# Output weights centred on the chip, so that the norms of three stages need no mean

## The chip, the cores and the metric

One Trainium2 chip, one core of it. The metric is the device time of one execution in microseconds (us), the median of several. The engines are TensorE (PE; its weight loads are PEld), VectorE (DVE), ScalarE (ACT), GpSimd (POOL) and SyncE (SP), which issues the transfers.

## The reference

Two transformer layers over 4096 tokens of width E = 128, four blocks in all, each followed by the same residual and norm:

```
x = layernorm(x + attention0(x))      # stage 0: lightning attention, 16 heads of 8, own norm and gate inside
x = layernorm(x + experts0(x))        # stage 1: 32 experts, top 8, and a shared one
x = layernorm(x + attention1(x))      # stage 2: causal linear attention, 16 heads of 64, then @ Wo
x = layernorm(x + x + experts1(x))    # stage 3: 16 experts, top 4, and a shared one
layernorm(x) = (x - mean(x)) / sqrt(var(x) + 1e-5), over the 128 features
```

The output of a norm has mean zero over its features. If the weights that make a block's output are centred too (from each row of the output matrix, its mean over the 128 output features is taken away), then the residual x + y of the stages 1 to 3 has mean zero already, up to rounding.

## The kernel before

**Layout.** Activations stay in SBUF as XT, 128 features on the partitions and 4096 tokens along the free dimension. A stage works through 8 groups of 512 tokens; `main(stage, g, ...)` is a group's work on an engine, cut into units (38 in stage 0, 68 in stage 1, 80 in stage 2, 36 in stage 3). Groups 2 to 5 of a stage run in a hardware loop, the others are written out.

**Stage 1 and 3** (`main13`): experts go in pairs; a pair has four units: gate (TensorE product, silu on ScalarE), up (product, multiplied on VectorE), weight (the routing weights spread by a product, multiplied on VectorE in `weigh`) and down. Products of weights and activations are done in three passes of a high and a low part (`product`, lines 454 to 456). So the hidden tile is split, too: h_hi on ScalarE (L766), h_lo on GpSimd (L1259, two pairs behind, issued at a gate unit after what is hooked there), and `down` of pair s - 3 runs in the unit "down" of pair s. The sum of all down products stays in bank 6. The weights are split into high and low parts in the first group of a stage, by ScalarE and VectorE (L769, L991; L863, L1032 in stage 2).

**Stage 2** (`main2`): units are q products (8), then for each chunk of 128 tokens kv products, transposes of k (kT), masked scores (sc, VectorE's masks L1051), state update products (U, L649), numerators (num) and transposes of y (yT); four banks are used as a ring, and a product waits until the job four before it is read. ScalarE takes relu and exp of q and k (L850, L851) two at a time, VectorE combines them (L1024).

**The tail.** What follows a group's sum is hooked into the units of the next group, on every engine at the same unit: the table TAIL gives, for each stage, the steps in order, each with a number of units after the step before it; `placed` adds them up (and squeezes them if they are too many for the units), and the hook of a unit issues the steps that fall on it ahead of the unit's own work. In the last group of a stage the steps are hooked into the next stage's first group, and after stage 3 they stand alone. The steps of a norm are

- r (VectorE, L1213): residual plus the sum in the bank; wo0 to wo3 ahead of it in stage 2 are the product with Wo (L706),
- mean (TensorE, L715): a 128x128 matrix of 1/128 times r, 512 columns, float32, two passes, into bank T,
- c (VectorE, L1218): r minus T,
- sq (ScalarE, L905), var (TensorE, L670), ve (VectorE, L1221), pow (GpSimd, L1326: var + eps to the power -1/2), bc (TensorE, L676: spread over the partitions), xo (VectorE, L1230: the normed group, to XT or xo).

In stages 0 and 2 the routing of the next stage follows: xt, logit, sig, then parts 0 to 8 on VectorE (`route`: L1114 to L1173, small instructions that each wait for the one before), cwT and cw. Stage 0 has besides, ahead of r, the norm of the attention's own output o (o at L1182, amean L688, ac and so on), which is not touched.

**Queues.** Each engine works strictly in the order in which its instructions were issued; an engine waits for a semaphore with everything behind it. The transfers of the weights are issued by SyncE: stage 1's at the start (lines 436), stage 2's right after the routing selectors, stage 3's when stage 1 is done.

Of the kernel before, what the change touches and what calls it, by code (L numbers as in the profile page):

```python
# [25 lines left out]
ALU = mybir.AluOpType  # L26
# [55 lines left out]
def units2():  # L82
    order = [("q", p) for p in range(PAIRS)] + [("kv", 0), ("kv", 1), ("kT", 0)]
    for c in range(NC):
# [29 lines left out]
     ("an", 0), ("agb", 1), ("aog", 0), ("awo", 2), ("r", 1), ("mean", 3), ("c", 1), ("sq", 0.5), ("var", 2.5),  # L114
# [9 lines left out]
)  # L124
DRAIN = ("h1", "d0", "h2", "d1", "d2")
# [89 lines left out]
def build(nc, a, out):  # L215
    with ExitStack() as ctx:
# [87 lines left out]
        r = sb("r", [P, GROUP])  # L304
        sq = sb("sq", [P, GROUP])
        ogb = sq
        var = sb("var", [P, NC])
        rstd = sb("rstd", [P, NC])
        minus_half = sb("minus_half", [P, NC])
# [30 lines left out]
        d_cst, d_w0, d_sel = sem("constants_loaded"), sem("stage0_weights_loaded"), sem("selectors_loaded")  # L340
        d_w13 = [sem("stage1_weights_loaded"), sem("stage3_weights_loaded")]
        d_w2 = sem("stage2_weights_loaded")
        d_out = sem("output_stored")
        init_pool, ident_ready, sel_ready = sem("pool_init_done"), sem("ident16_ready"), sem("selectors_ready")
        passed_pool, passed_dve = sem("passed_pool"), sem("passed_dve")
# [105 lines left out]
        def _(pe):  # L451
# [228 lines left out]
            def tail(stage, g, par, k):  # L680
                n, rn, i = tails(stage, g), routes(stage, g), stage // 2
                if k == "amean":
                    if isinstance(g, int) and g == 0:
                        pe.wait_ge(d_cst, 16)
                        pe.wait_ge(d_tail, 48)
                    wait(pe, t_cw, g)
                    pe.wait_ge(a_o, g + 1)
                    pe.matmul(T[:, :], mean_w, o, start=True, stop=True).then_inc(a_mean, 1)  # L688
                elif k == "avar":
                    pe.wait_ge(a_sq, g + 1)  # L690
                    variance(a_var)
                elif k == "abc":
                    pe.wait_ge(a_rs, g + 1)
                    spread(a_bc)
                elif k == "awo":
                    pe.wait_ge(a_og, g + 1)
                    pe.matmul(T[:, :], w0[:, 3, :], og, start=True, stop=True).then_inc(a_y, 1)
                elif k in ("d0", "d1", "d2"):
                    down(i, g, NPAIR[i] + 1 - LAG + int(k[1]))
                elif k in ("wo0", "wo1", "wo2", "wo3"):  # L700
                    m = int(k[2])
                    if m == 0:
                        pe.wait_ge(c_yT, g * 8 + 8)
                        pe.wait_ge(c_y, g * NC + NC)
                    for p in range(2 * m, 2 * m + 2):
                        last = pe.matmul(bank[6][:, :], w2o[:, p, :], yT2[:, p, :],  # L706
                                         start=(p == 0), stop=(p == PAIRS - 1))
                    if m == 3:
                        last.then_inc(c_y_out, 1)
                elif k == "mean":  # L710
                    pe.wait_ge(t_r, n + 1)
                    wait(pe, t_xo, n)
                    if stage:
                        wait(pe, t_cw, {1: NG, 2: g + NG, 3: 2 * NG}[stage])
                    pe.matmul(T[:, :], mean_w, r[:, :], start=True, stop=True).then_inc(t_mean, 1)  # L715
                elif k == "var":
                    pe.wait_ge(t_sq, n + 1)
                    variance(t_var)
                elif k == "bc":
                    pe.wait_ge(t_rs, n + 1)  # L720
                    spread(t_bc)
                elif k == "logit":
                    pe.wait_ge(t_xo, n + 1)
                    for c in range(NC):
                        last = pe.matmul(T[:, c * EXPERTS[i]:(c + 1) * EXPERTS[i]], xo[:, c * CH:(c + 1) * CH],
                                         w_route[i][:, :], start=True, stop=True)
                    last.then_inc(t_logit, 1)
                elif k == "cwT":
                    if stage == 0 and isinstance(g, int) and g == 0:
                        pe.wait_ge(ident_ready, 1)  # L730
                    pe.wait_ge(t_cwp, rn + 1)
                    for c in range(NC):
                        last = pe.transpose(T16[0:96, c * CH:(c + 1) * CH], parts[:, c, :, :], ident16[:, :])
                    last.then_inc(t_cwt, 1)
# [5 lines left out]
        def _(act):  # L740
# [80 lines left out]
            def main13(i, g, par, hook):  # L821
                n = NPAIR[i] + 1
                first = isinstance(g, int) and g == 0
                for u, (step, s, _) in enumerate(units_ffn(i)):
# [2 lines left out]
                    hook(u)  # L827
                    if u == 0 and first:
                        act.wait_ge(d_w13[i], 16)
                        if i == 0:  # L830
                            act.wait_ge(a_attn, NG * NC)
                        else:
                            act.wait_ge(c_num, NG * NC * 3)
                        split_weights(i, 0)
                        split_weights(i, 1)
# [60 lines left out]
            def tail(stage, g, par, k):  # L896
# [4 lines left out]
                    act.wait_ge(a_c, g + 1)  # L901
                    act.activation(sq[:, :], r[:, :], ACT.Square).then_inc(a_sq, 1)
                elif k == "sq":
                    act.wait_ge(t_c, n + 1)
                    act.activation(sq[:, :], r[:, :], ACT.Square).then_inc(t_sq, 1)  # L905
                elif k == "sig":
                    act.wait_ge(t_logit, rn + 1)
                    wait(act, t_cwp, rn)
                    act.activation(sg[i][:, :, :, 0:EXPERTS[i] // RG],
                                   T[:, 0:NC * EXPERTS[i]].rearrange("p (c g k) -> p c g k", c=NC, g=RG),  # L910

                                   ACT.Exp if i else ACT.Sigmoid, scale=-1.0 if i else 1.0).then_inc(t_sig, 1)
                elif k == "cw":
                    act.wait_ge(t_cwt, rn + 1)
                    act.activation(CW[:, cols(g)], T16[0:96, 0:GROUP], ACT.Copy).then_inc(t_cw, 1)
# [5 lines left out]
        def _(dve):  # L921
# [55 lines left out]
            def main13(i, g, par, hook):  # L977
# [10 lines left out]
                def split_weights(s):  # L988

                    dve.wait_ge(f_wh[i], s + 1)  # L990
                    dve.tensor_tensor(w_lo[i][:, s, :, :], w_f[i][:, s, :, :], w_hi[i][:, s, :, :].bitcast(F32),  # L991
                                      ALU.subtract).then_inc(f_wl[i], 1)

# [24 lines left out]
            def main2(g, par, hook):  # L1018
# [8 lines left out]
                for u, (step, c, m) in enumerate(UNITS2):  # L1027
# [26 lines left out]
                    elif step == "num":  # L1054
# [23 lines left out]
                        else:  # L1078
# [3 lines left out]
                                last = dve.tensor_tensor(S2[rows, :, w_], S2[rows, :, w_], u2[rows, :, w_], ALU.add)  # L1082
                            last.then_inc(c_add, 1)

            def main(stage, g, par, hook):
                if stage == 0:
                    main0(g, par, hook)
                elif stage == 2:
# [327 lines left out]
```

## Time and profile before

| | |
|---|---|
| median of 3 runs | 1597.8 us (1596.86 to 1599.91) |
| the profiled execution | 1599.8 us |
| its span, first to last instruction | 1598.0 us |
| TensorE busy, 8816 instructions | 1491.2 us |
| VectorE busy, 2358 instructions | 977.9 us |
| ScalarE busy, 1115 instructions | 599.9 us |
| GpSimd busy, 385 instructions | 393.3 us |
| mean granted TensorE clock | 0.976 of full speed |

Stage 0 takes about 368 us of the span, stage 1 about 360, stage 2 about 647 and stage 3 about 223 (by the first product of each). In a timeline, a line has start, duration, engine, line of the kernel, operation, output and inputs, and in brackets how long the engine had been idle and what ended it. A line with "x2" is two instructions of one kind, with the time from the first's start to the last's end. The time of a matmul includes some pipeline, so starts are the better measure of what TensorE's products cost. The granted clock is in parts of full speed (2.4 GHz); 0.50 is 1.2 GHz.

### The profile page before, as it was taken

What the parts mean: (1) busy time and instruction counts of PE and PEld (TensorE: products, weight loads), DVE (VectorE), ACT (ScalarE), POOL (GpSimd) and SP (SyncE); (2) the same over time, 40 slices, a digit from 0 to 9 for tenths busy, and PEclk for the clock granted to TensorE, in tenths of its full rate; (3) what the DMA queues carried; (4) which work ended last, traced back from release to release, by engine and by line L of the source; (5) the groups of instructions that cost most, each with busy time, mean ns of one, the idle gap of its engine ahead of it and who ended that gap; (6) DMA issues with size and microseconds to landing.
All of it is one profiled execution on the core that took longest, in us unless ns stands there. A gap on an engine that the chain in (4) does not pass through costs nothing.

```text
span 1598.0 us, 25811 instructions
## 1 busy us (share of the span) xinstructions
PE 1491.2 (93%) x8816; PEld 1165.8 (73%) x8816; DVE 977.9 (61%) x2358; ACT 599.9 (38%) x1115; POOL 393.3 (25%) x385
## 2 busy tenths in 40 slices
PE   8999899998899999997999989888999999889997
PEld 5666576766577777775978787868787878657775
DVE  4666666666755555555667565747575757475553
ACT  2111110114444444445343434343434343344443
POOL 2211111122455555551000000000000000145654
PEclk9999999999999999999999999999999999899999
DMA  7000000000000000001000000000000000000000
GB/s 270 1 1 1 1 0 0 1 1 0 1 1 1 1 0 0 1 1 45 1 1 1 1 2 1 2 2 1 1 2 1 1 1 1 1 1 14 14 14 14
DMA packets 3938, 16.10 MB, mean 10 GB/s; under 512 B 1544, under 2 KB 1552, under 8 KB 3088
## 3 DMA queue, kind: packets, MB, share of 16 engines
q1 hardware_dynamic: 3824, 14.63, 2.5%
q8 instruction: 65, 1.06, 0.3%
q14 instruction: 49, 0.40, 0.1%
HBM read 12.53 MB, written 2.10 MB: 9 GB/s over the span
## 4 chain that ended last, share of the span: by engine, by line
PE 75%; DVE 14%; issue 6%; ACT 3%; POOL 1%; DVEq 0%; DMA 0%; POOLq 0%; ACTq 0%; SPq 0%
PE bank L454 10%; PE bank L456 10%; PE bank L455 10%; PE bank L517 6%; PE bank L641 5%; PE bank L497 5%; PE bank L649 4%; PE bank L706 4%; PE bank L638 4%; PE bank L567 3%; PE bank L676 2%; PE bank L622 2%; PE bank L656 2%; PE bank L670 2%; PE bank L715 1%
## 5 line engine op out<-in xcount | busy, mean ns | idle before, releaser
L1014 DVE TENSOR_TENSOR ft<-fs,bank 128x512 f32<-128x512 f32 x192 | 132.0, 688 | 182.8 <-PE bank L456 175.7
L1259 POOL TENSOR_TENSOR h_lo<-y_or_h,h_hi 128x512 fp32r<-128x512 f32 x144 | 185.8, 1293 | 198.9 <-ACT h_hi L766 198.9
L840 ACT ACTIVATE fs<-bank 128x512 f32<-128x512 f32 x208 | 124.5, 598 | 261.7 <-PE bank L456 261.7
L454 PE MATMUL bank<-x_hi,w_hi 128*128 128x512 f32 x480 | 209.6, 437 | 7.1 <-issue 3.0
L456 PE MATMUL bank<-x_hi,w_lo 128*128 128x512 f32 x480 | 191.7, 399 | 0.0
L455 PE MATMUL bank<-x_lo,w_hi 128*128 128x512 f32 x480 | 190.7, 397 | 0.0
L641 PE MATMUL bank<-v,probs 128*128 128x65 f32 x1024 | 142.3, 262 | 0.0
L1326 POOL TENSOR_TENSOR rstd<-var,minus_half 128x4 f32<-128x4 f32 x32 | 32.5, 1017 | 427.1 <-DVE var L1221 427.1
L641 PEld LDWEIGHTS bank<-v,probs 128*128 128x128 f32 x1024 | 134.7, 192 | 0.0
L850 ACT ACTIVATE fs<-bank 128x512 f32<-128x512 f32 x128 | 78.7, 615 | 143.5 <-PE bank L456 142.9
L517 PE MATMUL bank<-probs,arena 128*128 128x128 f32 x1024 | 123.5, 276 | 0.7 <-DVE probs L960 0.7
L497 PE MATMUL bank<-arena 128*128 128x512 f32 x256 | 118.7, 597 | 1.7 <-DVE arena L952 1.7
L517 PEld LDWEIGHTS bank<-probs,arena 128*128 128x128 f32 x1024 | 118.2, 192 | 1.6 <-DVE probs L960 1.6
L454 PE MATMUL bank<-h_hi,w_hi 128*128 128x512 f32 x208 | 115.0, 553 | 3.4 <-POOL h_lo L1259 3.4
L454 PEld LDWEIGHTS bank<-x_hi,w_hi 128*128 128x128 f32 x480 | 92.3, 192 | 34.9 <-issue 15.2
L638 PE MATMUL bank<-S,arena 128*128 128x130 f32 x512 | 111.5, 299 | 0.0
L455 PEld LDWEIGHTS bank<-x_lo,w_hi 128*128 128x128 f32 x480 | 91.9, 191 | 26.9 <-issue 7.9
L881 ACT ACTIVATE u<-bank 128x390 f32<-128x390 f32 (+1 forms) x96 | 42.9, 461 | 174.6 <-PE bank L649 173.9
L456 PEld LDWEIGHTS bank<-x_hi,w_lo 128*128 128x128 f32 x480 | 91.5, 191 | 21.6
L1259 POOL TENSOR_TENSOR h_lo<-arena,h_hi 128x512 fp32r<-128x512 f32 x64 | 82.9, 1295 | 85.8 <-ACT h_hi L766 85.8
L960 DVE TENSOR_TENSOR probs<-bank,cst 128x512 f32<-128x512 f32 x128 | 87.1, 689 | 26.8 <-PE bank L497 24.1
L649 PE MATMUL bank<-v,cst 128*128 128x130 f32 x512 | 74.8, 302 | 28.7 <-DVE probs L1051 28.7
(157 smaller groups left out, 2881.8 us busy)
## 6 DMA issues: line engine op xcount, KB each, us to landing
w_ffn<-in_w SPq DMA_DIRECT2D x1, 3264.0 KB, 22.4
XT<-in_x SPq DMA_DIRECT2D x1, 2048.0 KB, 11.0
out<-XT SPq DMA_DIRECT2D x8, 256.0 KB, 2.0
w_ffn<-in_w SPq DMA_DIRECT2D x1, 1728.0 KB, 7.1
w<-in_w SPq DMA_DIRECT2D x1, 1536.0 KB, 7.8
w<-in_sel SPq DMA_DIRECT2D x1, 1152.0 KB, 15.6
cst<-in_cst SPq DMA_DIRECT2D x1, 1024.0 KB, 6.6
w2o<-in_w2o SPq DMA_DIRECT2D x1, 512.0 KB, 7.7
```

What stands on the lines that cost most here:

```text
L454: pe.matmul(out_, w, x, start=start, stop=False)
L455: pe.matmul(out_, w, x_rest, start=False, stop=False)
L456: return pe.matmul(out_, w_rest, x, start=False, stop=stop)
L497: pe.matmul(bank[m][:, :], kz[:, m, c * CH:(c + 1) * CH], qbd[:, c, :, :], start=True, stop=True).then_inc(a_score, 1)
L517: last = pe.matmul(oc, vpad[:, c % 2, h, :], probs[:, c % 2, h, :], start=False, stop=(h == H0 - 1))
L638: pe.matmul(bank[4 + m][:, o_:o_ + 2 * W], q2[:, p, c * CH:(c + 1) * CH], S2[:, p, :], start=True, stop=False)
L641: last = pe.matmul(bank[4 + m][:, o_ + h * W:o_ + (h + 1) * W], probs[:, c % 2, 2 * p + h, :], v2[:, c % 2, 2 * p + h, :], start=False, st ...
L649: last = pe.matmul(b[:, o_:o_ + 2 * W], k2[:, c % 2, p * P:(p + 1) * P], v2[:, c % 2, 2 * p:2 * p + 2, :], start=True, stop=True)
L840: act.activation(fs[:, s % 2, :], bank[s % 2][:, :], ACT.Silu).then_inc(f_s[i], 1)
L960: dve.tensor_tensor(probs[:, c % 2, 4 * m:4 * m + 4, :], bank[m][:, :].rearrange("p (h t) -> p h t", h=4), mask0[:, 4 * m:4 * m + 4, :], A ...
L1014: dve.tensor_tensor(dst, fs[:, s % 2, :], bank[2 + s % 2][:, :], ALU.mult).then_inc(f_t[i], 1)
L1259: pool.tensor_tensor(h_lo[:, s % 3, :], fh[s % 3], h_hi[:, s % 3, :].bitcast(F32), ALU.subtract).then_inc(f_hl[i], 1)
```

## The change

It centres the output weights once, on VectorE, in `centre`: the sum over the 128 output features, times 1/128, subtracted in place. This is done three times: for stage 1's down weights (17 pairs with the shared expert, 2176 elements a partition) ahead of everything in stage 0's last group; for Wo (8 blocks, 1024 elements) ahead of stage 1's second group; for stage 3's down weights (9 pairs, 1152 elements) ahead of stage 2's last group. The steps mean and c are taken out of the tails of the stages 1 to 3, with their numbers of units; the square then waits for r, and the waits for bank T that the mean product had go to var. Stage 0's tail is as it was. Waits for `centred` are added where the weights are first used.

```diff
-    (("h1", 2), ("d0", 6), ("h2", 0), ("d1", 1), ("d2", 2), ("r", 3), ("mean", 0.5), ("c", 1), ("sq", 1),
+    (("h1", 2), ("d0", 6), ("h2", 0), ("d1", 1), ("d2", 2), ("r", 3), ("sq", 1),
      ("var", 2), ("ve", 0), ("pow", 1.5), ("bc", 5), ("xo", 0)),
-    (("wo0", 1.5), ("wo1", 6), ("wo2", 2), ("wo3", 2.5), ("r", 0), ("mean", 2), ("c", 2), ("sq", 0),
+    (("wo0", 1.5), ("wo1", 6), ("wo2", 2), ("wo3", 2.5), ("r", 0), ("sq", 0),
      ("var", 3.5), ("ve", 1), ("pow", 0.5), ("bc", 2), ("xo", 1), ("xt", 0), ("logit", 2), ("sig", 0.5), (0, 1),
      (1, 11), (2, 1.5), (3, 2), (4, 3), (5, 2), (6, 3), (7, 2), (8, 5), ("cwT", 6), ("cw", 0)),
-    (("h1", 0), ("d0", 2), ("h2", 2), ("d1", 1.5), ("d2", 2.5), ("r", 2), ("mean", 1), ("c", 5), ("sq", 3),
+    (("h1", 0), ("d0", 2), ("h2", 2), ("d1", 1.5), ("d2", 2.5), ("r", 2), ("sq", 3),
      ("var", 3.5), ("ve", 0.5), ("pow", 0), ("bc", 4), ("xo", 0)),
...
                     if m == 0:
+                        if isinstance(g, int) and g == 0:
+                            pe.wait_ge(centred, 2)
                         pe.wait_ge(c_yT, g * 8 + 8)
...
                 elif k == "mean":
                     pe.wait_ge(t_r, n + 1)
                     wait(pe, t_xo, n)
-                    if stage:
-                        wait(pe, t_cw, {1: NG, 2: g + NG, 3: 2 * NG}[stage])
                     pe.matmul(T[:, :], mean_w, r[:, :], start=True, stop=True).then_inc(t_mean, 1)
                 elif k == "var":
+                    if stage:
+                        wait(pe, t_xo, n)
+                        wait(pe, t_cw, {1: NG, 2: g + NG, 3: 2 * NG}[stage])
                     pe.wait_ge(t_sq, n + 1)
...
                         act.wait_ge(d_w13[i], 16)
+                        act.wait_ge(centred, 1 if i == 0 else 3)
...
                 elif k == "sq":
-                    act.wait_ge(t_c, n + 1)
+                    if stage:
+                        act.wait_ge(t_r, n + 1)
+                    else:
+                        act.wait_ge(t_c, n + 1)
...
                     dve.wait_ge(f_wh[i], s + 1)
+                    if s == 0:
+                        dve.wait_ge(centred, 1 + 2 * i)
...
+            def centre(w, n, done):
+
+                mean = w_mean[:, 0:n]
+                dve.tensor_reduce(mean, w, AX.X, ALU.add).then_inc(centre_step, 1)
+                dve.wait_ge(centre_step, 2 * done + 1)
+                dve.tensor_scalar(mean, mean, 1.0 / E, None, ALU.mult).then_inc(centre_step, 1)
+                dve.wait_ge(centre_step, 2 * done + 2)
+                dve.tensor_tensor(w, w, mean[:, :, None].to_broadcast([P, n, E]), ALU.subtract).then_inc(centred, 1)
+
             def main(stage, g, par, hook):
+                if stage == 1 and isinstance(g, int) and g == 1:
+                    dve.wait_ge(d_w2, 64)
+                    centre(w2o[:, :, :], PAIRS, 1)
+                elif stage % 2 == 0 and isinstance(g, int) and g == NG - 1:
+                    i = stage // 2
+                    dve.wait_ge(d_w13[i], 16)
+                    centre(w_f[i][:, :, 2, :], NPAIR[i] + 1, 2 * i)
```

## Rows read from the trace of the kernel before

**Rows 1.** The page: busy time of each engine, and the chain by engine.

```profile
PE 1491.2 (93%) x8816; PEld 1165.8 (73%) x8816; DVE 977.9 (61%) x2358; ACT 599.9 (38%) x1115; POOL 393.3 (25%) x385
...
PE 75%; DVE 14%; issue 6%; ACT 3%; POOL 1%; DVEq 0%; DMA 0%; POOLq 0%; ACTq 0%; SPq 0%
```

**Rows 2.** Busy time and granted clock of stretches; columns in the line that begins "core 0".

```profile
core 0: us, PE busy (x) PEld busy (x) DVE busy (x) ACT busy (x) POOL busy (x), PEclk, DMA share, GB/s
...
1448.90:1472.20 23.30, 23.30 (x108) 17.55 (x107) 13.10 (x21) 11.06 (x21) 13.74 (x11) 1.00 0.03 12
735.90:740.90 5.00, 4.99 (x10) 3.28 (x11) 1.04 (x2) 1.59 (x4) 0.00 (x0) 0.50 0.00 0
860.35:863.76 3.41, 3.41 (x19) 3.41 (x18) 1.53 (x6) 2.04 (x5) 0.00 (x0) 0.50 0.00 0
1109.50:1112.90 3.40, 3.34 (x15) 3.35 (x16) 2.81 (x9) 0.83 (x2) 0.00 (x0) 0.50 0.00 0
1348.70:1352.10 3.40, 3.38 (x30) 3.39 (x31) 2.93 (x8) 2.19 (x5) 0.00 (x0) 1.00 0.00 0
```

**Rows 3.** Timeline (start us, us, engine line): TensorE at a mean product, stage 1.

```profile
604.91 1.02 PE L715 MATMUL bank<-r,cst 128*128 128x512 f32 x2
605.76 0.38 PE L567 MATMUL bank<-CW,sel 96*128 x1
```

**Rows 4.** Timeline: the start of stage 0's last group.

```profile
320.55 0.68 DVE L1182 COPY arena<-bank 128x512 f32<-128x512 f32 x1
...
321.38 1.10 PE L688 MATMUL bank<-arena,cst 128*128 128x512 f32 x2 [0.35 <-DVE arena L1182]
```

**Rows 5.** Duration of VectorE instructions by line, ns: min/median/max.

```profile
L1160 DVE TENSOR_REDUCE wsum<-cw x16: 285/286/288, 80.7 to 1413.3; 128x4 f32<-128x128 f32 x16
...
L1024 DVE SCALAR_TENSOR_TENSOR arena<-ft,fs x64: 686/693/694, 731.6 to 1304.6; 128x512 f32<-128x512 f32 x64
...
L1157 DVE TENSOR_TENSOR mr<-mr,ch x16: 277/284/1352, 80.0 to 1412.6; 128x128 f32<-128x128 f32 x16
```

**Rows 6.** Timeline: the start of stage 2's first group.

```profile
735.91 2.07 PE L715 MATMUL bank<-r,cst 128*128 128x512 f32 x2 [5.50 <-DVE r L1213]
...
739.30 0.60 ACT L850 ACTIVATE fs<-bank 128x512 f32<-128x512 f32 x1 [4.25 <-PE bank L456]
```

**Rows 7.** Timeline: a group of stage 2, second and third chunk.

```profile
1091.31 2.06 PE L649 MATMUL bank<-v,cst 128*128 128x130 f32 x16
...
1092.83 0.17 DVE L1123 TENSOR_TENSOR gs<-top 128x16 f32<-128x16 f32 x1
...
1105.28 1.35 DVE L1157 TENSOR_TENSOR mr<-mr,ch 128x128 f32<-128x128 f32 x1
...
1109.56 3.67 PE L649 MATMUL bank<-v,cst 128*128 128x130 f32 x16 [4.01 <-DVE probs L1051]
```

**Rows 8.** Timeline: a group of stage 3, from the fourth pair to the spread.

```profile
1453.08 0.40 PE L454 MATMUL bank<-x_hi,w_hi 128*128 128x512 f32 x1
...
1453.78 0.39 PE L567 MATMUL bank<-CW,sel 96*128 x1
...
1454.57 1.30 POOL L1259 TENSOR_TENSOR h_lo<-arena,h_hi 128x512 fp32r<-128x512 f32 x1 [1.01 <-ACT h_hi L766]
...
1456.10 0.95 PE L670 MATMUL bank<-cst,sq 128*128 128x1 f32 x8
...
1456.89 1.29 POOL L1259 TENSOR_TENSOR h_lo<-y_or_h,h_hi 128x512 fp32r<-128x512 f32 x1 [1.02 <-ACT h_hi L766]
...
1458.15 1.00 POOL L1326 TENSOR_TENSOR rstd<-var,minus_half 128x4 f32<-128x4 f32 x1
...
1459.43 1.06 PE L676 MATMUL bank<-cst,rstd 128*128 128x128 f32 x8
```

**Rows 9.** Timeline: the spread in stage 3's first group.

```profile
1391.57 2.07 PE L676 MATMUL bank<-cst,rstd 128*128 128x128 f32 x8 [2.62 <-POOL rstd L1326]
```

**Rows 10.** Timeline: the end of the kernel.

```profile
1586.83 0.69 DVE L1213 SCALAR_TENSOR_TENSOR r<-XT,bank 128x512 f32<-128x512 f32 x1 [4.55 <-PE bank L456]
...
1589.45 0.63 ACT L905 ACTIVATE sq<-r 128x512 f32<-128x512 f32 x1 [6.46 <-DVE r L1218]
```

More of the change, by code:

```diff
@@ L306, in build @@
         ogb = sq
+        w_mean = sb("w_mean", [P, NPAIR[0] + 1])
         var = sb("var", [P, NC])
@@ L342, in build @@
         d_w2 = sem("stage2_weights_loaded")
+        centre_step = sem("centring_step")
+        centred = sem("output_weights_centred")
         d_out = sem("output_stored")
```

## The prediction

> **What bounds the kernel now.** I began with the page's first part and its chain. TensorE is busy for 93% of the span, and 75% of the chain that ended last is TensorE's, against 14% for VectorE [rows 1]. So a TensorE instruction that goes is time, and a VectorE one is time only where TensorE waits for it. The table of windows then shows the stages apart: a group of 512 tokens in stage 3 takes 23.30 us with TensorE busy for all of it at full clock [rows 2], and stage 1 looks the same around its mean product [rows 3]. Stages 0 and 2 are mixed. In stage 2 VectorE holds TensorE up once in each group, and behind such a hole the granted clock is at its lower level (0.50, 1.2 GHz) for a while [rows 2].
>
> **What goes.** 24 mean products (8 groups in each of stages 1 to 3). Each is two passes: from its start at 604.91 to the next product at 605.76 are 0.86 us [rows 3]. 24 subtractions of 0.69 us go from VectorE too, but count only where TensorE waits. In VectorE's queue nothing else becomes earlier by itself: the steps of the tail are tied to units of the next group's work, and with the two entries gone all later ones move 1.5 units up in stage 1, 4 in stage 2 and 6 in stage 3. I went through the queues by that new placement.
>
> **Stage 1, seven groups that overlap a stage 1 group.** New places: r at unit 14, the square at 15, var at 17, pow at 18, bc at 23. The square is done 0.7 us after r, two products before var. Between the end of the fourth pair's gate product (unit 16) and bc lie var and the products of units 17 to 22, some 4.1 us; GpSimd needs 3.9 for the hidden rest and pow (worked out below). It fits by a hair. Gain 7 x 0.87 = **6.1**.
>
> **The end of stage 1 in stage 2's first group.** TensorE stands 5.50 us at the mean, because r waits behind weight splitting on VectorE and the mean stands ahead of the next q product. ScalarE gets its next bank only at 739.30, after 4.25 us without work [rows 6], as what follows the hole runs at half clock [rows 2]. Without the mean, q3 has a free bank and runs at once, and ScalarE takes it without that wait. From there ScalarE sets the pace, so its 4.25 us are the gain, and xo no longer stands ahead of the copies of transposed keys: **4.5** (3 to 5.5).
>
> **Stage 2, seven groups.** The square now stands at the unit of r, ahead of ScalarE's next relu and exp, which costs what the mean gives: I find the numerator product 0.2 us earlier. Next, routing parts 1 and 2 (an estimate of 2.8 us from 1092.83 on [rows 7], eight small instructions with their waits at 0.35 each) move from behind the second chunk's masks to among them. TensorE's update products at 1091.31 waited for nothing [rows 7]; now they wait twice, 2.0 us in all. Parts 6 and 7 stood ahead of the third chunk's masks (1105.28 on) and cost TensorE a 4.0 us hole up to 1109.56, and 3.67 instead of 2.06 us for the 16 products behind it [rows 7], since the clock was at half. They move 4 units up and overlap the products better, but part 8 (five instructions, 1.9 us by the rate of the other parts) comes between the first and the second mask: holes of 0.7 and 1.9 us. Together a group ends 1.1 us earlier if the clock holds, 0.6 later if it falls. Of two holes of 1.9 us in this stage one was followed by the lower clock (from 860.35 on) and one was not (1348.70) [rows 2]. In the three groups outside the loop the hole is half as long and there is less to win. Bounds for all seven: 7 x -1.1 = -8 and 7 x +1.0 = +7; I take a gain of **1**, in the middle, as the clock decides it.
> One instruction of part 6 took 1352 ns instead of 284 in some groups (L1157, [rows 5]), with GpSimd's x_lo beside it. The Trainium skill (SBUF — State Buffer, section "SBUF: two separate sides") says that a VectorE operation with two SBUF inputs and a GpSimd one that reads SBUF lock each other out for a whole instruction. By the row alone, two groups would win 1.07 us each as part 6 leaves that unit; by the rule the state addition that takes its place there pays the same, and nothing is won. The sum above holds nothing for it.
>
> **The end of stage 2 in stage 3's first group.** The chain r, mean, c, square, var, pow ends in bc at 1391.57, after a hole of 2.62 us, and bc runs 2.07 us [rows 9] where it takes 1.06 at full clock [rows 8]. Without mean and c the chain is 1.9 us shorter (as at the end, below), which leaves 0.6 of the hole: 2.0; the mean's slot 0.86; and bc at full clock 1.0. **4** (1 to 5, as part 0 then stands ahead of a product that the pairs need).
>
> **Stage 3, seven groups.** The mean gives 0.86. But look at how pow gets its turn: GpSimd works in order, and pow stands behind the hidden rest h_lo that is issued at the last gate product. Now h_lo starts at 1456.89 and ends at 1458.18, pow runs 1458.15 to 1459.15, bc starts at 1459.43, though var had been done at 1457.05 [rows 8]. It just fits, since var, begun at 1456.10, and a further pair stand between. In the new placement pow is at unit 17 behind the h_lo of unit 16, and bc at 21. h_lo starts 1.49 us after the gate product ends (1453.08 to 1454.57), takes 1.3, pow 1.0, and 0.1 to start bc: 3.9 us [rows 8]. TensorE has between them up 0.70 (1453.08 to 1453.78), weight 0.23 (a third of that, being one pass of three), down 0.70, gate 0.70: 2.33. Hole 1.55 us. The square, now at unit 13, comes behind ScalarE's h_hi and is 0.3 late for var at 16. So each group is 1.55 + 0.3 - 0.86 = 1.0 us longer: **-7**. Bounds: +6 if pow slips ahead, -19 if each hole also drops the clock (1.7 us more a group).
>
> **The end.** Nothing covers the last tail. r ends at 1587.51 and the square starts at 1589.45 [rows 10]; it now starts 0.08 after r: **1.9**.
>
> **What is added.** Three centrings on VectorE: a reduction, a tiny scaling and a subtraction. A reduction of 128 elements takes 0.286 us, an operation with two SBUF inputs of 512 takes 0.69 [rows 5]; the slope between them is 1.06 ns an element, so 17 x 128 = 2176 elements take 2.45 us each way. With 0.17 for so small an operation as the scaling (L1123, [rows 7]) and about as much for each of two waits: 5.4 us. Its place is ahead of everything in stage 0's last group. There VectorE copies o at 320.55, right behind the state's update, the attention mean waits for it until 321.38 [rows 4], and TensorE has one product, the one before it, to do. Behind the centring on VectorE stand o's copy, q's and k's activation products: everything. So 5.4 is all on the path. The hole of 5.5 [rows 6] was followed by 5.0 us at half clock [rows 2], 2.5 lost; behind the 4.0 hole 1.6 were lost. I take 2.0: **-7.4** (-5.4 to -8). The wo centring (1024 elements, 2.8 us, up to 1.3 more where h_lo runs beside it) starts stage 1's second group: TensorE has both pairs of banks to fill, 4.7 us, so 0 (-1). The last (1152 elements, 3.1 us) starts stage 2's last group, where the first combination is wanted only two q products and two wo products later: 0 (-1). The new waits on `centred` at the heads of stages 1, 2 and 3 are met long before; the ones moved from mean to var also.
>
> **Sum.** 6.1 + 4.5 + 1 + 4 + 1.9 - 7 - 7.4 = 3.1 us less. The profiled execution took 1599.8 (span 1598.0 and 1.8 around it), so 1596.7 by its own time. The median of the three runs is 1597.8, 2.0 lower: **1594.7**.
>
> **Rivals.** (1) Clean removal: the hole in stage 3 does not come, for instance because ScalarE or GpSimd is earlier than I think. Stage 3 then gives 7 x 0.86 = 6 instead of -7: 1581.7. For it: zero holes in stage 3 now. Against: pow follows h_lo back to back [rows 8]. Chance 0.2. (2) Slower: the GpSimd queue in front of bc in stage 3, in place of the removed mean, with the clock following. Each hole of 1.55 us drops the clock and costs a further 1.7 us, 12 in seven groups: 1606.7. It decides where the holes are as long as the 1.9 us ones of stage 2, of which one in two was followed by the lower clock [rows 2]; mine are 0.35 shorter, and a ScalarE or GpSimd step that comes late by so much is enough. The Trainium skill (TensorE: Matmul & The Clock Gate, section "What's actually happening") has the throttled state as the default that activity releases, which would make every hole a danger; the trace shows it for the long ones only. Chance 0.2. (3) Stage 2's new waits drop the clock every time: 7 x 1.7 less the gain, 1603; chance 0.1. That the centring doesn't do what it says is hardly possible: each condition asks for a plain integer group and so holds once, outside the loops. The forecast keeps 0.5, by itself 1588 to 1601.
>
> **How the numbers follow.** 0.2%, or 3.2 us, is about what a measurement of this kernel can tell. Faster by more: the 0.2 of rival 1 and half of the forecast, 0.45, as its point lies on the bound. Within: the other half of it and the mild ends of rival 3, 0.28. Slower: 0.27. The range runs from rival 1 to rival 2, 1582 to 1606: half of either is left out.
>
> **What would show it.** VectorE: three reductions near 320, 430 and 1294, of about 2.4, 1.2 and 1.35 us. A TensorE hole near 321 of 5.5 us, with 0.50 behind it. In stage 3 bc (L676 before) waiting for pow about 1.5 us in each group, group length 24.3 instead of 23.3. Stage 1's groups 0.87 us shorter. In stage 2 two waits for masks at the second chunk, two at the third. I am wrong if stage 3's groups get shorter, or if the hole at 321 is much under 5 us.

## The result: 0.3% slower, and the profile after

The changed kernel takes 1602.16 us (median of 6 runs, 1601.49 to 1603.24), the kernel before 1597.12 in the same comparison (6 runs, 1594.33 to 1599.91): a ratio of 1.0031, 95% interval 1.0019 to 1.0044, or 5.0 us more where 3.1 less were forecast. The two profiled executions, 1601.57 and 1599.8, lie only 1.8 apart: the one of before lay 2.7 above its kernel's median, the one of after 0.6 below. What the traces can explain step by step is therefore 1.8 us, and the other 3.2 are the scatter of single executions.

The page of after: TensorE's busy time fell by 11.2 us and VectorE's by 8.3 against [rows 1], and the span still grew by 1.8.

```profile
PE 1480.0 (93%) x8768; PEld 1153.9 (72%) x8768; DVE 969.6 (61%) x2343; ACT 597.1 (37%) x1115; POOL 393.8 (25%) x385
...
PE 60%; DVE 10%; issue 5%; ACT 3%; POOL 2%; DVEq 0%; POOLq 0%; ACTq 0%
```

To see where, I took the start of the residual r (L1213 before, L1241 after), which stands in each of the 32 tails, in both traces. The fourth column is how much later the changed kernel is; its steps from row to row are the terms of my sum. A stage's last r closes its seventh tail, so the seven tails of a stage end at group 7.

```
tail of              before    after   after - before   the forecast for the step
stage 0, group 5     288.12   287.81      -0.31
stage 0, group 7     381.16   388.73      +7.57          +7.4  first centring
stage 1, group 7     735.18   737.76      +2.58          -6.1  stage 1
stage 2, group 0     819.75   818.69      -1.06          -4.5  end of stage 1
stage 2, group 7    1384.00  1380.82      -3.18          -1    stage 2
stage 3, group 0    1424.85  1420.00      -4.85          -4    end of stage 2
stage 3, group 7    1586.83  1590.64      +3.81          +7    stage 3
end of the span     1598.0   1599.8       +1.8           -1.9  end
```

**First centring**, timeline of after (start us, us, engine, line). The reduction and the subtraction of 2176 elements take 2.42 each, the scaling 0.18. TensorE's hole is 5.35, and its granted clock is at the lower level behind it, as the window below shows.

```profile
320.24 2.42 DVE L1100 TENSOR_REDUCE w_mean<-w_ffn 128x17 f32<-128x2176 f32 x1
...
322.90 2.42 DVE L1104 TENSOR_TENSOR w_ffn<-w_ffn,w_mean 128x2176 f32<-128x2176 f32 x1
325.25 0.68 DVE L1210 COPY arena<-bank 128x512 f32<-128x512 f32 x1
...
326.08 2.05 PE L691 MATMUL bank<-arena,cst 128*128 128x512 f32 x2 [5.35 <-DVE arena L1210]
```

Windows of after: the 5 us from 323.7, a group of stage 1 and one of stage 3 (r to r). Stage 1's group (from the tail of its third group to the next) lasts 40.99 where it lasted 41.73, TensorE busy throughout. Stage 3's lasts 24.6 where it lasted 23.3 [rows 2], 1.5 us of it idle, at full clock (1.00).

```profile
core 0: us, PE busy (x) PEld busy (x) DVE busy (x) ACT busy (x) POOL busy (x), PEclk, DMA share, GB/s
...
323.70:328.70 5.00, 2.62 (x3) 1.18 (x4) 3.37 (x4) 0.00 (x0) 1.26 (x1) 0.50 0.00 0
526.15:567.14 40.99, 40.99 (x187) 30.90 (x186) 22.68 (x37) 20.15 (x36) 24.18 (x20) 1.00 0.00 1
1469.10:1493.70 24.60, 23.09 (x107) 16.96 (x106) 12.39 (x22) 11.09 (x20) 13.72 (x11) 1.00 0.03 12
```

**Stage 3**, timeline of after. The answer to [rows 8]: h_lo is issued 1.49 after the gate product, takes 1.28, pow starts behind it and takes 1.01, and bc waits 1.31 us for it (its start is 1.71 behind its predecessor's instead of 0.23, so 1.48 lost). There is a second, small hole that before did not have: the down product waits 0.20 for the first h_lo.

```profile
1495.34 1.29 POOL L1287 TENSOR_TENSOR h_lo<-y_or_h,h_hi 128x512 fp32r<-128x512 f32 x1 [3.79 <-ACT h_hi L772]
...
1496.68 0.62 ACT L915 ACTIVATE sq<-r 128x512 f32<-128x512 f32 x1
1496.75 0.49 PE L457 MATMUL bank<-h_hi,w_hi 128*128 128x512 f32 x1 [0.20 <-POOL h_lo L1287]
...
1500.63 1.28 POOL L1287 TENSOR_TENSOR h_lo<-arena,h_hi 128x512 fp32r<-128x512 f32 x1 [2.39 <-ACT h_hi L772]
...
1501.87 1.01 POOL L1354 TENSOR_TENSOR rstd<-var,minus_half 128x4 f32<-128x4 f32 x1
...
1502.93 1.16 PE L679 MATMUL bank<-cst,rstd 128*128 128x128 f32 x8 [1.31 <-POOL rstd L1354]
```

**The passages between stages and the end**, timeline of after. At the end of stage 1 TensorE now stands 2.64 us at var, for the square, where it stood 5.50 at the mean [rows 6]. At the end of stage 2 bc waits 1.17 instead of 2.62 [rows 9], but still runs 2.08 us, and behind it TensorE stands 3.40 at the first routing product L570 whose operand VectorE brings late, where the kernel before stood 1.88 (its rows are the second fence). At the end the square follows r after 0.72 instead of 2.62 [rows 10].

```profile
739.28 1.08 PE L673 MATMUL bank<-cst,sq 128*128 128x1 f32 x8 [2.64 <-ACT sq L915]
...
1385.56 2.08 PE L679 MATMUL bank<-cst,rstd 128*128 128x128 f32 x8 [1.17 <-POOL rstd L1354]
...
1396.16 0.61 PE L570 MATMUL bank<-CW,sel 96*128 96x512 bf16 x1 [3.40 <-DVE arena L995]
...
1405.44 0.39 PE L570 MATMUL bank<-CW,sel 96*128 96x512 bf16 x1 [1.67 <-DVE y_or_h L995]
...
1409.49 0.39 PE L570 MATMUL bank<-CW,sel 96*128 96x512 bf16 x1 [1.57 <-DVE arena L995]
...
1590.64 0.69 DVE L1241 SCALAR_TENSOR_TENSOR r<-XT,bank 128x512 f32<-128x512 f32 x1 [4.57 <-PE bank L459]
1591.36 0.63 ACT L915 ACTIVATE sq<-r 128x512 f32<-128x512 f32 x1 [4.58 <-DVE r L1241]
```

```profile
1401.28 0.39 PE L567 MATMUL bank<-CW,sel 96*128 96x512 bf16 x1 [1.88 <-DVE arena L985]
...
1404.34 0.39 PE L567 MATMUL bank<-CW,sel 96*128 96x512 bf16 x1 [0.58 <-DVE y_or_h L985]
...
1410.29 0.61 PE L567 MATMUL bank<-CW,sel 96*128 96x512 bf16 x1 [3.47 <-DVE y_or_h L985]
```

### The profile page after: what moved, and what is told of

The parts are those of the page before. It is cut to its first block, busy times and chain, and to the rows that moved or that the text cites. A ratio compares the mean times of both kernels' runs of the same rounds, so it can differ in the third digit from the quotient of the medians.

```text
span 1599.8 us, 25673 instructions
## 1 busy us (share of the span) xinstructions
PE 1480.0 (93%) x8768; PEld 1153.9 (72%) x8768; DVE 969.6 (61%) x2343; ACT 597.1 (37%) x1115; POOL 393.8 (25%) x385
## 4 chain that ended last, share of the span: by engine, by line
PE 60%; DVE 10%; issue 5%; ACT 3%; POOL 2%; DVEq 0%; POOLq 0%; ACTq 0%
PE bank L457 10%; PE bank L459 10%; PE bank L458 10%; PE bank L644 6%; PE bank L641 4%; PE bank L711 4%; PE bank L652 3%; PE bank L570 2%; PE bank L659 2%; PE bank L679 2%; DVE probs L1063 2%; PE bank L614 1%; PE bank L625 1%; DVE S L1094 1%; POOL h_lo L1287 1%
## 6 DMA issues: line engine op xcount, KB each, us to landing
w_ffn<-in_w SPq DMA_DIRECT2D x1, 3264.0 KB, 23.3
XT<-in_x SPq DMA_DIRECT2D x1, 2048.0 KB, 11.5
```

## The experiments

The theory that they start from: removing the mean product pays, and two things eat it, namely that all later steps of a tail moved up with it, and the first centring. The kernel before was 1598.27, 1597.76 and 1597.80 us in the three comparisons; I give each ratio to it, its 95% interval, and differences by the medians.

**1. All steps at their old places.** Only the numbers of units of the square change, so that every later step stands where it stood.

```diff
-("r", 3), ("sq", 1),      -("r", 0), ("sq", 0),      -("r", 2), ("sq", 3),
+("r", 3), ("sq", 2.5),    +("r", 0), ("sq", 4),      +("r", 2), ("sq", 9),
```

> The change, but with the units of the two steps taken out given to the square, so that the square, var, pow and bc stand where they stood before. My theory: the change loses in stage 3 because pow falls behind the hidden rest on GpSimd and bc waits 1.3 us for it; with the old places a stage 3 group takes 22.5 us (24.6 in the change), stage 1's groups 40.86, and the whole some 14.7 us less in stage 3, 0.8 in stage 1 and up to 5 in stage 2: about 1583, 14 below the kernel before. Rival: the loss comes from the removal itself (TensorE's slots next to the mean were partly shadows of one another), then stage 3's groups stay above 23.3 and the whole above 1597.

1580.75 us, ratio 0.9896 (0.9882 to 0.9911): 21.4 less than the changed kernel and 17.5 less than before. Stage 1's groups take 40.87, stage 3's 22.94, and stage 2 gains 8.7 between its first and its seventh tail, where the changed kernel gained 0.7; up to the eighth tail it is 9.4 and 2.1. The expected 1583 came close by two misses that cancel: against the changed kernel's trace stage 3 is 11.9 us shorter, not 14.7, and stage 2 is 7.3 shorter, not up to 5. The removal itself pays; with the new places it does not.

**2. Old places in stage 3 alone.**

```diff
-("r", 2), ("sq", 3),
+("r", 2), ("sq", 9),
```

> The change with the old places in stage 3 alone. My theory: stage 3's seven groups go from 24.6 to 22.5 us, 14.7 less than the change, 1587.5. Rival (the groups are limited by something else that the mean hid): less than half of it, above 1595.

1591.63 us, ratio 0.9961 (0.9948 to 0.9973): 10.5 less than the changed kernel, between the 14.7 expected and the rival's 7 at most. bc waits for nothing, so the hole went as expected; but the groups take 22.94, not 22.5. Its timeline shows why: the second product of this fence, down's first, stands 0.20 us for h_lo and starts 0.58 behind the routing product L570.

```profile
1490.87 1.28 POOL L1287 TENSOR_TENSOR h_lo<-y_or_h,h_hi 128x512 fp32r<-128x512 f32 x1 [3.79 <-ACT h_hi L772]
...
1491.70 0.39 PE L570 MATMUL bank<-CW,sel 96*128 x1
...
1492.28 0.49 PE L457 MATMUL bank<-h_hi,w_hi 128*128 128x512 f32 x1 [0.20 <-POOL h_lo L1287]
```

h_lo is ready 1.28 us after its start, whatever TensorE does. In the other pairs down's first product starts 0.02 to 0.05 behind the routing product, and its second 0.46 behind it; here the second comes 0.92 behind, so 0.45 is lost. In the kernel before the mean product filled that time. Only 23.35 - 22.94 = 0.41 of its 0.86 us comes back; the rest has turned into waiting.

**3. Stage 3's broadcast later.** The square stays at its new place; bc moves from 4 to 8 units behind pow.

```diff
-     ("var", 3.5), ("ve", 0.5), ("pow", 0), ("bc", 4), ("xo", 0)),
+     ("var", 3.5), ("ve", 0.5), ("pow", 0), ("bc", 8), ("xo", 0)),
```

> The changed kernel with the broadcast of stage 3's rstd 8 units behind its last power instead of 4; all other steps as in the changed kernel. Theory (the square three units nearer left rstd late, and TensorE waits for it ahead of the broadcast, 1.3 us in each group): the hole ahead of L679 is gone, the groups of stage 3 take 23.0 to 23.2 instead of 24.6, and the time is some 11 us less, 1591. Rival (the hole stands for GpSimd's queue and only moves to the next instruction that waits for it, xo or h_hi): groups of 24 or more, 1600 to 1602.

1591.61 us, ratio 0.9956 (0.9943 to 0.9969): 10.5 less than the changed kernel, the same as experiment 2 and as expected. Groups take 23.03. (The square stands six units nearer to r than before, not three as the expectation has it.) pow still stands behind h_lo; bc now comes 0.9 us after it has ended, and GpSimd's order costs nothing:

```profile
1496.85 1.29 POOL L1287 TENSOR_TENSOR h_lo<-arena,h_hi 128x512 fp32r<-128x512 f32 x1 [2.39 <-ACT h_hi L772]
1498.10 1.01 POOL L1354 TENSOR_TENSOR rstd<-var,minus_half 128x4 f32<-128x4 f32 x1
...
1500.00 1.05 PE L679 MATMUL bank<-cst,rstd 128*128 128x128 f32 x8
```

**4. Old places in stage 2 alone** (the other two as in the changed kernel).

```diff
-("r", 0), ("sq", 0),
+("r", 0), ("sq", 4),
```

> The changed kernel with the steps of stage 2 alone at their old places, those of stages 1 and 3 at the new ones. Theory (8 of the 11 us between the changed kernel and the one before by all places lie in the parts and steps of stage 2 that came 4 units earlier): stage 2 gains some 8 us more, 1594. Rival (what stage 2 gained with all places kept came from where the clock fell in one execution): less than 3 us under the changed kernel, 1599 or more.

1594.64 us, ratio 0.9982 (0.9971 to 0.9993): 7.5 less than the changed kernel, as expected; 12 runs, so not one lucky execution. So the places cost 10.5 us in stage 3 and 7.5 in stage 2; with 21.4 for all three, some 3 are left for stage 1 and for what the parts do to each other. Which of the moved steps costs stage 2 its 7.5 was not taken apart.

**5. A small first centring.** Only one of the 17 pairs of stage 1's down weights is centred; the other 16 are left as they are, so this kernel leaves out nearly all of stage 1's mean.

```diff
-                    centre(w_f[i][:, :, 2, :], NPAIR[i] + 1, 2 * i)
+                    centre(w_f[i][:, 0:(1 if i == 0 else NPAIR[i] + 1), 2, :], 1 if i == 0 else NPAIR[i] + 1, 2 * i)
```

> The change with the first centring cut to one of its 17 pairs (16 pairs of stage 1's down weights stay uncentred, so stage 1's norm is left without its mean). VectorE's three instructions then take some 0.9 us instead of 5.2. My theory: the whole 5.2 us stood on the path and cost a clock drop besides, 7.9 in all; 7 less than the change, 1595, and no half clock near 324. Rival: part of it was hidden, 4 us less or fewer.

1595.61 us, ratio 0.9986 (0.9977 to 0.9994): 6.5 less than the changed kernel. The tail of stage 0's seventh group is 0.59 late instead of 6.89, and the granted clock stays at 1.00 there. The first centring's price is near the forecast, hole and clock together.

**6. The three centrings alone**, put into the kernel before. Mean and subtraction stay; on weights that are centred already they compute a mean that is zero but for rounding.

```diff
+                if stage == 1 and isinstance(g, int) and g == 1:
+                    dve.wait_ge(d_w2, 64)
+                    centre(w2o[:, :, :], PAIRS, 1)
+                elif stage % 2 == 0 and isinstance(g, int) and g == NG - 1:
...
```

> The kernel before with the three centrings added and nothing removed (the means are computed and subtracted as before). My theory: the first costs 7.9 us, the other two nothing, as VectorE has slack there: 1605, 8 above the kernel before. Rival: the other two cost up to 3 us each, 1608 to 1611.

1602.7 us, ratio 1.0030 (1.0019 to 1.0041): 4.4 more than before, not 8. The trace is 7.95 late at stage 1's first tail and still 8.2 at stage 2's second; the Wo centring cost nothing to speak of. Between stage 2's second and seventh tail 5.1 of it come back: the mean granted clock there is 0.97 instead of 0.96, which by the traces' own clock records is 20.5 us at the lower level instead of 30.7. The last centring costs nothing either (3.06 late before and after).

**7. The first centring in six pieces**, with all places kept. Pieces of three pairs stand in groups 0, 1, 6 and 7 of stage 0, behind the mask of the state update.

```diff
+ PIECES = ((0, 3), (1, 0), (1, 3), (NG - 2, 0), (NG - 2, 3), (NG - 1, 0))
...
+                        if isinstance(g, int) and (g, c) in PIECES:
+                            s0 = 3 * PIECES.index((g, c))
+                            n_ = min(3, NPAIR[0] + 1 - s0)
...
+                            centre(w_f[0][:, s0:s0 + n_, 2, :], n_)
```

> The kernel with all steps at their old places (e1_places_kept), and the first centring cut into six pieces of three pairs (the last of two), each put into VectorE's idle time behind the mask of the state update in the groups 0, 1, 6 and 7 of stage 0, with the scaling folded into the subtraction. Theory (the first centring holds TensorE for 5 us and costs some 2 us of clock in the stretch behind it, because the last group of stage 0 waits for VectorE): no hole of its own is left near 320 us, and the time is 7 us under e1_places_kept, 1573.5 to 1574.5. Rival (VectorE is late for the work that follows each piece, six times over 0.5 to 1 us): over 1578, with new waits on VectorE in groups 0, 1, 6 and 7.

1584.34 us (5 runs, 1578.03 to 1586.47), ratio 0.9899 (0.9883 to 0.9915): 3.6 more than experiment 1 by the medians, where 7 less were expected. The ratios of the two (0.9899 and 0.9896) are not apart, so what is shown is that the 7 did not come. The rival's number came, but not by its mechanism. In stage 0 the pieces cost nothing: the seventh tail comes 6.2 us earlier than in experiment 1, and stage 1 keeps that (6.5 at its last tail). Stage 2 and its end then lose 12. The profiled execution is the slowest of the five, with a mean granted clock of 0.973 over the whole; the fastest, 1578.03, had 0.978. The windows of the two over stage 2, experiment 1 ahead, then this one, show a lower mean clock (PEclk) in every stretch, though TensorE is idle for less time in all (52.5 us against 57.3 in these 655):

```profile
735.00:900.00 165.00, 153.79 (x1173) 133.18 (x1173) 104.65 (x244) 75.78 (x152) 5.16 (x5) 0.99 0.00 1
900.00:1065.00 165.00, 147.10 (x1123) 127.31 (x1124) 103.00 (x281) 63.69 (x128) 5.89 (x6) 0.97 0.01 2
1065.00:1225.00 160.00, 147.78 (x1121) 129.31 (x1118) 101.83 (x279) 62.93 (x127) 5.92 (x6) 0.97 0.00 1
1225.00:1390.00 165.00, 149.01 (x1143) 128.59 (x1142) 112.30 (x309) 62.13 (x121) 11.48 (x11) 0.97 0.01 1
```

```profile
735.00:900.00 165.00, 156.74 (x1200) 136.43 (x1199) 101.95 (x239) 70.84 (x141) 6.16 (x6) 0.98 0.00 1
900.00:1065.00 165.00, 147.25 (x1073) 127.14 (x1071) 100.08 (x275) 63.21 (x127) 4.75 (x5) 0.93 0.01 1
1065.00:1225.00 160.00, 146.94 (x1114) 128.85 (x1115) 101.65 (x279) 61.16 (x123) 5.78 (x6) 0.96 0.00 1
1225.00:1390.00 165.00, 151.55 (x1146) 131.59 (x1145) 108.56 (x287) 61.58 (x122) 9.86 (x10) 0.96 0.00 1
```

By these mean clocks TensorE spends an estimated 56 us at the lower level where it was 33. Half of the difference, 11.5, is about what was lost.

**8. The first pair cast earlier** (experiment 7, and in stage 3 ScalarE casts pair 0's hidden values ahead of the third silu).

```diff
+                    if i == 1 and s == 2:
+                        split_hidden(i, g, 0)
...
-                    if s >= 2:
+                    if s >= 2 and not (i == 1 and s == 2):
```

> The kernel of e5_spread, and in stage 3 ScalarE casts the first pair's hidden values ahead of the third silu. Theory (the mean product of stage 3 stood in the shadow of the first h_lo, so that without it TensorE waits there instead, and 0.4 of its 0.86 us in each group is not gained): the groups of stage 3 take 22.5 instead of 22.9 and the time is 2.8 to 3 us under e5_spread. Rival (the third silu is then late for its own pair and TensorE waits there as long): no difference from e5_spread, or slower by 1 to 3 us.

1583.99 us (1577.64 to 1585.16), 0.35 less than experiment 7, which the scatter of either does not resolve. The trace says more: the 0.20 us hole is gone and stage 3's groups take 22.67 instead of 22.93. So the wait for h_lo is real, but the routing product ahead of down now starts 0.43 us behind its predecessor instead of 0.23, and some 0.2 us of the 0.45 stays lost there.

**9 to 12. A later start.** In four kernels SyncE's first transfer waits for GpSimd's clearing of v: experiment 7, experiment 1, the changed kernel and the kernel before.

```diff
+            sp.wait_ge(init_s2, 2)
             sp.dma_start(x_flat[:, 0:GROUP], a["x"][:, 0:GROUP]).then_inc(d_x0, 16)
```

> The kernel of e5_spread, and SyncE's first transfer waits until GpSimd has set v, which moves the whole kernel some 2.4 us later and changes nothing else. Theory (what e5_spread lost again in stage 2, 27 us more at half clock than the kernel with all places kept, hangs on when its waits arrive, not on what the pieces do): stage 2 takes another time than in e5_spread, by more than 2 us, and the median is not e5_spread's plus 2.4, but anything from 5 less to 5 more. Rival (the pieces of the centring cost it): e5_spread's stage 2 again within 1 us, and the time 2.4 us over it, 1586.5.

1586.69 us, 2.35 more than experiment 7.

> The kernel of e1_places_kept with the same shift of some 2.4 us. If the shift alone decides where the clock falls in stage 2, its stage 2 differs from e1_places_kept's by more than 2 us, and the median lies between 1580 and 1588. Rival: e1_places_kept's plus 2.4, 1583.

1584.33 us, 3.6 more than experiment 1; stage 2 within 0.1 us of it.

> The changed kernel with the same shift of some 2.4 us. Theory (the five us by which it is slower are the steps' places and the first centring, and the clock in stage 2 adds or takes a few us more by chance of arrival): between 1600 and 1607. If its loss were all a matter of arrival, it would fall to 1597 or less.

1605.34 us, ratio 1.0045 (1.0032 to 1.0057), 3.2 more than the changed kernel.

> The kernel before with the same shift of some 2.4 us. If arrival decides where the clock falls, its stage 2 differs from the kernel before's by more than 2 us, and the median is not the one before plus 2.4, but from 1595 to 1604; the rival says 1600 and the same stage 2.

1599.82 us, ratio 1.0016 (1.0007 to 1.0026), 2.0 more than before.

The medians come out 2.0 to 3.6 later, roughly the 2.4 of the rival; the first tails moved by 1.3 to 2.7 us in the traces, less than the 2.4 expected in three of them. The single executions tell something else: from stage 1's last tail to stage 3's first, experiment 9's is 3.6 us shorter than experiment 7's, 10's equal to experiment 1's, 11's 1.3 and 12's 2.4 shorter than those of after and before: more than the 2 us that the theory asked for in two of the four. So one execution's stage 2 can differ by that much without any step moved, but the start does not account for the loss of experiment 7. Nor does one kernel keep to one time: experiment 10's six executions are four of 1582.8 to 1585.0 at a mean clock of 0.980 or 0.981, and two of 1589.2 and 1589.6 at 0.974. That this loss hangs on when stage 0 hands over to what follows, as the 5.1 us that came back in experiment 6 suggest from the other side, was not shown; its cause stays open.

## Why the prediction was wrong

The forecast named the right places, but most of its sizes were too kind. Its gains were 17.5 against 14.4 of losses; in the profiled pair the gains are 14.4 and the losses 16.5 (0.3 comes back from an earlier start). The steps that failed most are two: the end of stage 2, where the sum priced the hole at bc and not the waits behind it, and stage 3, where the removed mean product was counted at its full 0.86 us. Step by step, in the profiled pair:

- **First centring**, -7.4: measured -7.9 in the two traces, -6.5 in the medians of experiment 5, and -4.4 in experiment 6, where stage 2 gave some of it back. The duration was worked out as 2.45 each way and is 2.42; the hole was 5.35 for 5.4 forecast. Wo and last centring: 0, as said.
- **Stage 1**, +6.1: measured +5.0. "It fits by a hair" held, and no hole came. But its six whole groups became 0.79 shorter on average, not 0.87; with the old places (experiment 1) it is 0.90. The seventh mean, at the border to stage 2, gave nothing in this execution and 0.7 in experiment 1's (and in experiment 4's, where stage 1 has the new places). The new places cost 0.11 us a group.
- **End of stage 1**, +4.5: measured +3.6. TensorE does not go on at once when the mean is gone: var waits 2.64 us for the square instead. That the next wait is the square's was left out. ScalarE's wait of 4.25 is gone, as said.
- **Stage 2**, +1: measured +2.1, and 0.7 against the trace of experiment 12, the kernel before started later, so part of the agreement is luck of the execution. The forecast's middle was also not one: it works out 0.6 us a group for the bad case and then bounds it with 1.0. The waits came as forecast (0.64 and 1.00 at the second chunk for 2.0, 0.19 and 2.07 at the third for 0.7 and 1.9), but together they are 3.9 us, where one hole was 4.01. Over the seven groups TensorE is idle for 45.8 us instead of 43.3, at a mean clock of 0.98 instead of 0.97: the clock did not eat the gain. What the forecast did not have is that the places cost this stage 7.5 us in the medians (experiment 4).
- **End of stage 2**, +4: measured +1.7, the largest miss, and 0.7 against experiment 12. The hole at bc shrank by 1.45, to 1.17 and not 0.6, and bc kept running at half clock, 2.08 us; its 1.0 was not won. What failed is that the sum holds nothing for what stands behind bc, though its range of 1 to 5 named such a wait: the three longest waits for routing products there are 3.40, 1.67 and 1.57, together 6.64, where the kernel before has 1.88, 0.58 and 3.47, together 5.93. The changed kernel's other traces have this step within 0.2 us (39.2 to 39.4 from r to r, for 40.9 before), so it is not one execution's chance.
- **Stage 3**, -7: measured -8.7. The hole before bc was forecast at 1.55 and is 1.48. The 0.3 for a square too late for var did not come: var starts 0.24 behind the product ahead of it. What failed is "The mean gives 0.86": it gives 0.41, as experiments 2 and 3 show, because h_lo of the first pair was hidden behind it. I had looked for what waits behind the moved steps, not for what the removed product was covering. These terms make 1.07 a group, and the loop's groups are 1.27 longer; 0.1 of the rest is bc's own 1.16 instead of 1.05, the other 0.1 stands in experiment 3 too. Rival 2 had this place and said the clock would follow; it did not (1.00 over the group).
- **End**, +1.9: measured +2.0.

Together the steps came out 4.9 us worse than summed: from 3.1 less to 1.8 more. The further 3.2 up to the 5.0 of the medians is that the forecast moved both kernels by the same 2.0 from execution to median, while before's execution lay 2.7 above its median and after's 0.6 below. A sum of 3 us out of terms of up to 7 could not carry a chance of 0.45 for faster.

The clean removal of rival 1 (1581.7) exists: experiment 1, with all steps kept in place, takes 1580.75 and has the lowest median of all versions here. That the number is rival 1's is luck: rival 1 had 6 us from stage 3 and 1 from stage 2, and experiment 1's trace has 3.3 and 9.4.

In stage 2, part 6's long instruction is gone: L1157 took 1352 ns in two groups [rows 5], and of its 16 counterparts in the changed kernel none is over 285. But it has only moved. The cast at the head of part 8 (L1197) now stands beside x_lo in seven groups of stage 2 and takes 0.86 to 0.98 us there, against a shortest of 215 ns:

```profile
L1185 DVE TENSOR_TENSOR mr<-mr,ch x16: 279/280/285, 79.7 to 1407.8; 128x128 f32<-128x128 f32 x16
...
L1197 DVE CAST parts<-cw x16: 215/544/980, 83.8 to 1410.7; 128x128 bf16<-128x128 f32 x16
...
1104.75 1.27 POOL L1281 TENSOR_TENSOR x_lo<-XT,x_hi 128x512 fp32r<-128x512 f32 x1 [29.47 <-ACT x_hi L762]
...
1105.24 0.86 DVE L1197 CAST parts<-cw 128x128 bf16<-128x128 f32 x1
```

The Trainium skill (SBUF — State Buffer, section "SBUF: two separate sides") states that a VectorE operation with two SBUF inputs and a GpSimd one that reads SBUF lock each other out for a whole instruction. From it I had taken that the state addition in part 6's old place would pay the same. It did not, since it ended at 1102.24 and x_lo began at 1104.75; the cast, which has one input, paid instead. That the comparison and x_lo hold each other up is borne out by the rows at the very end of this document.

## What to carry to other kernels

When a product is taken out of a queue, ask what it was covering, in the trace, at the instruction behind it: only what is left after that operand's own arrival is won. Where the order of work is written by units, take a step out and give its units to the next one, so that nothing else moves; then move one step at a time. Here that alone is 21.4 us, more than the whole change is worth. And where several large terms of both signs cancel, the forecast's sign deserves little trust, whatever the care in each term.

## What was not expected of the hardware

Which of two instructions that shut each other out is held up is settled by less than 50 ns. In one group of stage 2, experiment 1 starts VectorE's comparison 0.01 us ahead of GpSimd's x_lo. The comparison takes 0.28, x_lo 1.39 instead of some 1.27, and the next VectorE instruction 1.12 instead of 0.29:

```profile
930.64 0.28 DVE L1185 TENSOR_TENSOR mr<-mr,ch 128x128 f32<-128x128 f32 x1
930.65 1.39 POOL L1281 TENSOR_TENSOR x_lo<-XT,x_hi 128x512 fp32r<-128x512 f32 x1 [25.31 <-ACT x_hi L762]
931.07 1.12 DVE L1187 TENSOR_TENSOR cw<-mr,sg 128x128 f32<-128x128 f32 x1
...
934.69 1.67 PE L652 MATMUL bank<-v,cst 128*128 128x130 f32 x6 [3.61 <-DVE probs L1063]
```

In experiment 7 x_lo is 0.04 us ahead, and the comparison itself takes 1.37; TensorE then waits 3.91 instead of 3.61:

```profile
926.82 1.26 POOL L1290 TENSOR_TENSOR x_lo<-XT,x_hi 128x512 fp32r<-128x512 f32 x1 [25.31 <-ACT x_hi L763]
926.86 1.37 DVE L1194 TENSOR_TENSOR mr<-mr,ch 128x128 f32<-128x128 f32 x1
928.38 0.29 DVE L1196 TENSOR_TENSOR cw<-mr,sg 128x128 f32<-128x128 f32 x1
...
931.16 1.23 PE L653 MATMUL bank<-v,cst 128*128 128x130 f32 x4 [3.91 <-DVE probs L1082]
```

The second thing is that an early gain can be lost again with no step in between that costs more work: the 6.5 us that experiment 7 was ahead at the end of stage 1 were 5.5 us behind at the start of stage 3, at a mean granted clock of 0.93 instead of 0.97 between 900 and 1065 us. Why the clock was lower there stays open.
